# Second attention: head outputs kept as 64-row parts that GpSimd adds, and an output projection with half the products

## The chip, the cores and the metric

The kernel runs on one core of one Trainium2 chip. The metric is the device time in microseconds (us) of one execution; the median of several runs is quoted. The engines of the core are TensorE (PE, the matrix unit; PEld is its weight load), VectorE (DVE), ScalarE (ACT) and GpSimd (POOL), each with its own instruction queue, in order; SyncE (SP) starts the transfers. They meet only through semaphores.

## What is computed

Four sequences of 512 tokens with 128 features pass through an embedding, a first attention, a feed-forward layer with product keys, a second attention and a layer with 16 experts. Only the second attention is changed. Its reference, cut to the core (8 heads of 64, 4 sequences here):

```python
q = hidden_states @ w_q          # (B, S, 128) @ (128, 512)
k = hidden_states @ w_k
v = hidden_states @ w_v
s = jnp.einsum('qhd,khd->qhk', q / sqrt(64), k)
e = jnp.exp(s - max(s))
attn = einsum('khf,qhk->qhf', v, e) / e.sum(-1)
out = attn.reshape(B, S, 8 * 64) @ w_out + b_out      # w_out: (512, 128)
h = h + out
```

The input of the attention is the layer norm of `h`.

## The kernel before, in words

**Values in two parts.** The products with the exponentials use a 32-bit format of reduced precision (`fp32r`), so each value is kept as a high part and a low part, the rest. For the values the two lie side by side: `mD.v` has 128 columns a head, 64 of the high part and 64 of the low part. The product `pv` of a head therefore gives 128 rows in a PSUM bank (4 or 5, by turns): rows 0 to 63 are the high part's share of the output and rows 64 to 127 the low part's share, and the output of the head is their sum. `outT` copies this bank as it is to `oT1[:, g, :]`, g being the head. The sum is left to the projection: `wo1` holds the 64 rows of each head's output weights twice, so one product over 128 rows adds the two shares.

**The loop over units.** One sequence has 32 units (`UNITS`), 8 heads (`hd = s // 4`) times 4 tiles of 128 queries (`j = s % 4`). Each engine runs a loop of steps s over them, shifted against each other:

- TensorE in step s: logits of unit s into one of three banks, transposes (`expT`) of the normalised exponentials of unit s-3, and `pv` of unit s-8. The first `pv` of a head waits for the low parts of all four of its units.
- VectorE in step s: row maximum of unit s, reciprocal of the row sum of unit s-1, and the low part (`expT_lo`) of the transposed exponentials of unit s-4.
- ScalarE in step s: exponential of unit s, high part (`expT_hi`, a cast) of unit s-3, and, where s is 12, 16, ... 40, `outT` of head (s-12)/4, queued behind the cast and ahead of the next exponential. The copy for the last three heads (steps 32, 36 and 40) comes after the last exponential.
- GpSimd in `normalise`, one after the other: exponentials of a unit times the reciprocal (L381).

The last units drain the pipeline. In that time VectorE makes the statistics and the scaling of the next layer norm, GpSimd its `rstd` (`rstd_step`, L371), TensorE the transposes (L1174), ScalarE their copy (L453).

**Between sequences.** `heads1(b + 1, b)` makes queries (4 products of 512 columns, L1451), keys (8, L1451) and values (4, L1454) of the next sequence in four banks by turns; ScalarE evicts the high parts (L655, L656, L658, L660) and VectorE the low parts (L1077, L1079, L1083, L1087). A query bank holds two heads, so ScalarE evicts it in two instructions of 64 rows, rows 0 to 63 (L655) and rows 64 to 127 (L656). Between keys and values stands `project1(b)`, the projection of the sequence before: for each of 4 tiles 8 products of 128 x 128 (L1232), one for each head, and one for the bias (L1233). It waits until all heads' outputs are in SBUF. VectorE then adds the bank to `h` (`residual`, L774).

**The last sequence.** Its attention is followed directly by `project1`. Inside it, after tiles 0 and 2, TensorE transposes the layer norms of the second and third sequence for the experts (`transpose_early`). For these, VectorE runs `layer_norm(lnE, 1, ...)` and `layer_norm(lnE, 2, ...)`, and GpSimd the `rstd_step` of each, which nothing on GpSimd precedes once the normalisations are over.

**Order.** All orders are written out by hand in the engine blocks; there is no planner. `ots` counts the outputs copied, `proj` the projections, `pv` the units of products, `nr` the normalisations.

Of the kernel before, what the change touches and what calls it, by code (L numbers as in the profile page):

```python
# [13 lines left out]
def tower(nc, x_idx, val_idx, num_rows, mask_idx, event_table, value_table, tok_w1, tok_b1, tok_w2b2,  # L14
# [4 lines left out]
    ALU, ACT, AX = mybir.AluOpType, mybir.ActivationFunctionType, mybir.AxisListType  # L19
    ds = bass.ds  # L20

    P = 128
    B, S, D = 4, 512, 128
    TPB = S // P
# [3 lines left out]
    H = 8  # L28
    UNITS = H * TPB
# [3 lines left out]
    DH1 = 64  # L33
# [23 lines left out]
    with ExitStack() as ctx:  # L57
# [3 lines left out]
        def sem(name):  # L61
            return ctx.enter_context(nc.semaphore(name))

        bank = [ctx.enter_context(nc.psum_tensor(f"bank{i}", [P, 512], F32))[:, :] for i in range(2)]
# [142 lines left out]

        sD = Scope()
        mD = AttentionMemory("a1", sD, 2)
        oT1 = sD.sb("oT1", [P, H, S])  # L210
        wo1 = sD.sb("wo1", [P, H, D])
        wq1 = wd_t[:, 0:512]
        QP = H // 2
        NP1 = QP + H + TPB
# [85 lines left out]
        affT_ps, affT_sb, gT_rdy, gN_ps, gN_rdy = sem("affT_in_psum"), sem("affT_in_sbuf"), sem("gT_ready"), sem("gN_in_psum"), sem("gN_ready")  # L300
        hid_ps, hid_sb, y_ps, y_add, b2_ps = sem("hid_in_psum"), sem("hid_ready"), sem("y_in_psum"), sem("y_added"), sem("b2_in_psum")
        seq_done = sem("sequence_done")
        y0_sb, ld_wo1 = sem("y0_in_sbuf"), sem("ld_wo1")

        block = ctx.enter_context(nc.Block())
# [3 lines left out]
        def _(sp):  # L309
# [25 lines left out]
            sp.dma_start(wk1, a1_wk).then_inc(ld_a1, 16)  # L335
            sp.dma_start(wv1, a1_wv).then_inc(ld_a1, 16)
            sp.wait_ge(ffn_add, NT)
            sp.dma_start(wo1[:], a1_wo.rearrange("p (h d) -> p h d", h=H)).then_inc(ld_wo1, 16)
            sp.dma_start(w1_flat, moe_w1).then_inc(ld_moe, 16)
            sp.dma_start(w2_flat, moe_w2).then_inc(ld_moe, 16)  # L340
            for n, b in enumerate((1, 2, 3, 0)):
# [7 lines left out]
        def _(pool):  # L349
# [19 lines left out]
            def rstd_step(ln, i, n):  # L369
                pool.wait_ge(ln.var, i + 1)  # L370
                nc.gpsimd.tensor_tensor(rstd[:, 0:n], veps[:, 0:n], mhalf[:, 0:n], ALU.pow).then_inc(ln.rstd, 1)  # L371

            def normalise(a, b, early_ln=None):
                m = a.mem
                for s in range(UNITS):
                    if early_ln is not None and s == UNITS - 7:
                        rstd_step(early_ln, b + 1, TPB)
                    pool.wait_ge(a.rc, b * UNITS + s + 1)
                    if s >= 3:
                        pool.wait_ge(a.tr, b * UNITS + s - 2)  # L380
                    nc.gpsimd.tensor_tensor(m.en[:, s % 3, :], m.e[:, s % 3, :],  # L381
                                            m.rrec[:, s % 4:s % 4 + 1].to_broadcast([P, S]),
                                            ALU.mult).then_inc(a.nr, 1)
# [57 lines left out]
            with pool.Fori(0, B - 1) as b:  # L441
                normalise(a1, b)
                rstd_step(lnD, b + 1, TPB)
            normalise(a1, B - 1)
            with pool.Fori(0, B) as b:
                rstd_step(lnE, b, TPB)


# [1 line left out]
        def _(act):  # L450
# [5 lines left out]
            def attention(a, b, next_ln=None, n=None, dst=None, tail=None, early_ln=None):  # L456
# [19 lines left out]

                def outT(g):
                    act.wait_ge(a.pv, b * UNITS + TPB * a.group * (g + 1))
                    nc.scalar.copy(a.oT[:, g, :], bank[4 + g % 2]).then_inc(a.ots, 1)

                for s in range(UNITS + 9):
                    if s == UNITS - 3 and early_ln is not None:
# [685 lines left out]
        def _(pe):  # L1168
# [56 lines left out]

            def project(a, b, wo, bo, beside=None):

                pe.wait_ge(a.ots, b * a.groups + a.groups)
                for j in range(TPB):
                    dst = bank[6][:, j * D:(j + 1) * D]  # L1230
                    for g in range(a.groups):
                        mm(dst, a.oT[:, g, j * P:(j + 1) * P], wo(g), start=(g == 0), stop=False)  # L1232
                    last = mm(dst, ones[0:1, :], bo, start=False, stop=True)  # L1233
                    if j == TPB - 1:
                        last.then_inc(a.proj, 1)
                    elif beside is not None:
                        beside(j)
# [365 lines left out]
```

## Time and profile before

| | |
|---|---|
| median of 3 runs | 1234.35 us (1233.3 to 1235.46) |
| the profiled execution | 1238.24 us, its span 1236.1 us |
| PE, PEld busy | 85%, 67% |
| DVE, ACT, POOL busy | 82%, 56%, 39% |
| granted TensorE clock, mean | 0.945 |
| second attention, from the first logits to the last projection | about 796 to 1095 us of the span |

Busy shares are means over stages with different limits, so each stage is read by itself. A TensorE matrix product in 32 bits appears as two instructions in the records, and their busy times overlap. The granted clock is a share of full speed, 1.00 being 2.4 GHz and 0.50 being 1.2 GHz. In the rows, an arrow after the idle time names what ended it.

### The profile page before, as it was taken

The page shows a single profiled execution, that of the slowest core. Times are in us where ns is not written, and L with a number is a line of the kernel's source. Part 1 is how long each engine was busy: PE and PEld are TensorE (multiplying, and loading weights), DVE is VectorE, ACT ScalarE, POOL GpSimd, SP SyncE. Part 2 cuts the span into 40 slices and gives each one's busy share as a digit, 9 for nine tenths or more (in the row PEclk, how much of TensorE's full clock was granted, in tenths as well). Part 3 has the DMA queues.
Part 4 walks back from the last instruction along what each step waited for, and adds up shares of the span by engine and source line. Part 5 has one row for each costly group of instructions (what it writes and reads, how often), then busy time and mean ns, then how long its engine had stood idle before and what let it go on. Part 6 is the DMA issues. An engine that isn't in the chain of part 4 may idle for free.

```text
span 1236.1 us, 24014 instructions
## 1 busy us (share of the span) xinstructions
PE 1053.2 (85%) x7816; PEld 832.9 (67%) x7816; DVE 1014.7 (82%) x3131; ACT 690.9 (56%) x1481; POOL 481.6 (39%) x459
## 2 busy tenths in 40 slices
PE   5598887879859888888898887798898988989997
PEld 4466655667548787877887787385675756767675
DVE  6797888979799999999999982696785976944787
ACT  2696868879443443444434431595684966826332
POOL 6671643708415334346333432171460724600000
PEclk9698898998879999999999988899999999979999
DMA  4310000000000000000000001100000000000000
GB/s 111 108 59 1 1 0 0 0 0 1 1 1 2 2 2 1 2 2 2 2 2 2 1 2 38 82 2 1 0 0 0 0 0 1 2 1 1 1 15 19
DMA packets 6424, 14.36 MB, mean 12 GB/s; under 512 B 1855, under 2 KB 4482, under 8 KB 5762
## 3 DMA queue, kind: packets, MB, share of 16 engines
q1 hardware_dynamic: 5314, 11.16, 2.6%
q0 software_dynamic: 1024, 2.10, 0.7%
q8 instruction: 49, 0.80, 0.3%
q14 instruction: 37, 0.30, 0.1%
HBM read 12.20 MB, written 1.05 MB: 11 GB/s over the span
## 4 chain that ended last, share of the span: by engine, by line
issue 34%; DVE 27%; PE 24%; POOL 7%; ACT 5%; DVEq 1%; POOLq 0%; DMA 0%; SPq 0%; ACTq 0%
PE quad L1498 5%; POOL a_en L381 5%; PE bank L1493 5%; DVE w_v L1002 4%; DVE i L919 4%; DVE a_negmax L738 3%; PE quad L1396 3%; PE bank L1339 2%; PE bank L1407 2%; DVE one_u L1008 2%; POOL wu L362 2%; PE bank L1376 2%; DVE bi L940 2%; DVE pair_s L924 1%; DVE b L930 1%
## 5 line engine op out<-in xcount | busy, mean ns | idle before, releaser
L381 POOL TENSOR_TENSOR a_en<-a_e,a_rrec 128x512 f32<-128x512 f32 x256 | 265.3, 1040 | 296.8 <-DVE a_rrec L745 290.8
L465 ACT ACTIVATE a_e<-bank,a_negmax 128x512 f32<-128x512 f32 x256 | 176.8, 691 | 52.5 <-DVE a_negmax L738 44.9
L738 DVE TENSOR_REDUCE a_negmax<-bank 128x1 f32<-128x512 f32 x256 | 174.6, 685 | 20.8 <-PE bank L1265 12.7
L407 POOL TENSOR_TENSOR vals<-relu_in,g_sb 128x512 f32<-128x512 f32 x80 | 126.0, 1616 | 154.0 <-DVE one_u L1008 116.1
L1201 PE MATMUL quad<-a_eT,a_v 128*128 128x512 f32 x512 | 178.4, 440 | 7.4 <-DVE a_eT L751 7.4
L1376 PE MATMUL bank<-xnT,wd 128*128 128x128 f32 x1024 | 138.9, 293 | 34.4 <-ACT relu_in L570 34.2
L1376 PEld LDWEIGHTS bank<-xnT,wd 128*128 128x128 f32 x1024 | 128.6, 203 | 42.8 <-ACT relu_in L570 42.5
L1189 PE MATMUL quad<-ident,a_en 128*128 128x128 f32 x704 | 114.7, 288 | 11.4 <-POOL a_en L381 10.9
L1407 PE MATMUL bank<-wu,vals 128*128 128x128 f32 x1024 | 119.7, 279 | 4.8 <-issue 4.8
L751 DVE TENSOR_TENSOR a_eT<-quad,a_eT 128x512 fp32r<-128x512 f32 x176 | 120.4, 684 | 4.0 <-ACT a_eT L474 3.3
L1407 PEld LDWEIGHTS bank<-wu,vals 128*128 128x128 f32 x1024 | 118.4, 196 | 4.9 <-issue 4.9
L1189 PEld LDWEIGHTS quad<-ident,a_en 128*128 128x128 f32 x704 | 87.6, 146 | 50.2 <-POOL a_en L381 32.9
L474 ACT CAST a_eT<-quad 128x512 fp32r<-128x512 f32 x176 | 102.3, 581 | 7.9 <-PE quad L1189 7.4
L1201 PEld LDWEIGHTS quad<-a_eT,a_v 128*128 128x128 f32 x512 | 81.9, 195 | 21.7 <-DVE a_eT L751 14.4
L570 ACT ACTIVATE relu_in<-bank 128x512 f32<-128x512 f32 x128 | 73.2, 593 | 37.5 <-PE bank L1376 36.9
L1433 PE MATMUL bank<-a_kT,a_qT 128*128 128x512 f32 x256 | 81.1, 403 | 9.6 <-DVE a_v L1087 6.9
L1498 PEld LDWEIGHTS quad<-wu,hidT 128*128 128x128 f32 x512 | 67.0, 192 | 31.0 <-issue 27.6
L1396 PEld LDWEIGHTS quad<-w_v,one_u 128*128 128x128 f16 x2048 | 66.2, 98 | 21.8 <-DVE one_u L1008 13.6
L1396 PE MATMUL quad<-w_v,one_u 128*128 128x64 f16 x2048 | 71.1, 195 | 11.3 <-DVE one_u L1008 9.6
L606 ACT COPY g_sb<-quad 128x512 f32<-128x512 f32 x16 | 9.4, 587 | 125.4 <-PE quad L1396 125.4
L681 ACT ACTIVATE hidT<-bank,b1e 128x512 f32<-128x512 f32 x64 | 44.0, 687 | 60.8 <-PE bank L1493 60.5
L1008 DVE TENSOR_TENSOR one_u<-iota_u,uv 128x2048 f16<-128x2048 f16 x64 | 74.1, 1216 | 0.0
(225 smaller groups left out, 2051.8 us busy)
## 6 DMA issues: line engine op xcount, KB each, us to landing
wd<-in_pk_down SPq DMA_DIRECT2D x1, 2048.0 KB, 8.1
wu<-in_pk_up SPq DMA_DIRECT2D x1, 2048.0 KB, 12.6
wu<-in_moe_w SPq DMA_DIRECT2D x2, 1024.0 KB
out<-h SPq DMA_DIRECT2D x4, 256.0 KB, 2.3
wd<-in_num_rows SPq DMA_DIRECT2D x1, 512.0 KB
q_st<-in_pk_wqT SPq DMA_DIRECT2D x1, 512.0 KB, 6.0
q_st<-in_pk_keys SPq DMA_DIRECT2D x1, 512.0 KB, 7.6
wd<-in_a_wk SPq DMA_DIRECT2D x1, 512.0 KB
```

The lines of the kernel that those rows point to most:

```text
L381: nc.gpsimd.tensor_tensor(m.en[:, s % 3, :], m.e[:, s % 3, :], m.rrec[:, s % 4:s % 4 + 1].to_broadcast([P, S]), ALU.mult).then_inc(a.nr, 1)
L407: nc.gpsimd.tensor_tensor(*weigh_args(t, c, k, g_sb[:, slot, :])).then_inc(vals_pool, 1)
L465: nc.scalar.activation(m.e[:, s % 3, :], bank[LOGITS[s % 3]][:, :], ACT.Exp, bias=m.negmax[:, s % 4:s % 4 + 1], accum_out=m.rowsum[:, s % ...
L474: nc.scalar.copy(m.eT[:, hd % 2, 0, :, j * P:(j + 1) * P], bank[ET[s % 3]].rearrange("p (c n) -> p c n", c=TPB)).then_inc(a.hi, 1)
L738: V.tensor_reduce(m.negmax[:, s % 4:s % 4 + 1], bank[LOGITS[s % 3]][:, :], AX.X, ALU.max, negate=True).then_inc(a.mx, 1)
L751: V.tensor_tensor(part[:, 1], bank[ET[s % 3]].rearrange("p (c n) -> p c n", c=TPB), part[:, 0].bitcast(F32), ALU.subtract).then_inc(a.lo, 1)
L1189: last = tp(bank[ET[s % 3]][:, c * P:(c + 1) * P], m.en[:, s % 3, c * P:(c + 1) * P], ident[:])
L1201: last = mm(bank[4 + g % 2], m.v[:, c, hd, :], m.eT[:, hd % 2, part, c, :], start=(hd % a.group == 0 and c == 0 and part == 0), stop=(hd % ...
L1376: last = mm(bank[g % 2][:, q * P:(q + 1) * P], wd[:, IG * g + q, :], xnT_tile(t), start=True, stop=True)
L1396: made = mm(quad[:, 2 * (c % 2) + i // half_pair, cols], one_u[:, pair // 2, :, pair % 2], w_v[:, pair // 2, k, :, :, pair % 2].rearrange( ...
L1407: last = mm(bank[6][:, 0:D], vals[:, v, :], wu[:, v, :], start=(v == 0), stop=(v == NV - 1))
L1498: last = mm(bank[2 + e % 2][:, j * D:(j + 1) * D], hidT[:, e % 2, j * P:(j + 1) * P], w2e[:, e, :], start=True, stop=True)
```

## The change

The output of a pair of heads is kept as one tile of 128 rows, with head 2p in rows 0 to 63 and head 2p+1 in rows 64 to 127, after the two shares have been added. ScalarE copies each head's bank in two instructions of 64 rows: the high part's share to `o_parts[rows, pair % 2, 0, :]` and the low part's to `o_parts[rows, pair % 2, 1, :]`, where `rows` is the half that belongs to the head; so for an even head the second copy reads rows 64 to 127 and writes rows 0 to 63, and for an odd head the first reads rows 0 to 63 and writes rows 64 to 127. GpSimd adds the two parts of a pair into `oT1[:, pair, :]`. The additions of the first two pairs stand in its loop, ahead of the normalisation of units 18 and 26, those of the last two behind it. ScalarE waits before the first copies of the third and fourth pair for the addition two pairs back. The projection has 4 products a tile instead of 8, with weights that are no longer doubled, and waits for the additions. On GpSimd the last sequence's two additions stand between the first `rstd_step` of the experts' layer norms and the others.

```diff
-        oT1 = sD.sb("oT1", [P, H, S])
-        wo1 = sD.sb("wo1", [P, H, D])
+        oT1 = sD.sb("oT1", [P, H // 2, S])
+        wo1 = sD.sb("wo1", [P, H // 2, D])
+        o_parts = sD.sb("o_parts", [P, 2, 2, S])
...
+            def add_parts(b, pair):
+                pool.wait_ge(a1.ots, b * H + 2 * pair + 2)
+                nc.gpsimd.tensor_tensor(oT1[:, pair, :], o_parts[:, pair % 2, 0, :], o_parts[:, pair % 2, 1, :],
+                                        ALU.add).then_inc(o_added, 1)
+
+            def last_parts(b):
+                for pair in range((UNITS - 1 - 10) // (2 * TPB), H // 2):
+                    add_parts(b, pair)
...
+                    if a is a1 and s >= 10 + 2 * TPB and (s - 10) % (2 * TPB) == 0:
+                        add_parts(b, (s - 10) // (2 * TPB) - 1)
                     pool.wait_ge(a.rc, b * UNITS + s + 1)
...
                 normalise(a1, b)
                 rstd_step(lnD, b + 1, TPB)
+                last_parts(b)
             normalise(a1, B - 1)
-            with pool.Fori(0, B) as b:
+            rstd_step(lnE, 0, TPB)
+            last_parts(B - 1)
+            for b in range(1, B):
                 rstd_step(lnE, b, TPB)
...
-                    nc.scalar.copy(a.oT[:, g, :], bank[4 + g % 2]).then_inc(a.ots, 1)
+                    if a is a0:
+                        nc.scalar.copy(a.oT[:, g, :], bank[4 + g % 2]).then_inc(a.ots, 1)
+                    else:
+                        if g >= 4 and g % 2 == 0:
+                            act.wait_ge(o_added, b * (H // 2) + g // 2 - 1)
+                        rows = slice(g % 2 * DH1, (g % 2 + 1) * DH1)
+                        nc.scalar.copy(o_parts[rows, g // 2 % 2, 0, :], bank[4 + g % 2][0:DH1, :])
+                        nc.scalar.copy(o_parts[rows, g // 2 % 2, 1, :], bank[4 + g % 2][DH1:P, :]).then_inc(a.ots, 1)
...
-                pe.wait_ge(a.ots, b * a.groups + a.groups)
+                if a is a0:
+                    pe.wait_ge(a.ots, b * a.groups + a.groups)
+                else:
+                    pe.wait_ge(o_added, b * (H // 2) + H // 2)
                 for j in range(TPB):
                     dst = bank[6][:, j * D:(j + 1) * D]
-                    for g in range(a.groups):
+                    for g in range(a.groups if a is a0 else H // 2):
                         mm(dst, a.oT[:, g, j * P:(j + 1) * P], wo(g), start=(g == 0), stop=False)
```

## Rows read from the trace of the kernel before

**Rows 1.** Busy time in stretches: start:end, length, busy us by engine, clock, DMA.
```profile
840.00:848.00 8.00, 6.03 (x23) 4.38 (x22) 4.05 (x16) 2.39 (x5) 1.08 (x2) 0.79 0.00 0
918.00:926.00 8.00, 5.73 (x31) 4.04 (x29) 5.42 (x19) 4.25 (x9) 2.93 (x3) 1.00 0.00 0
953.00:997.00 44.00, 41.38 (x233) 32.59 (x234) 40.80 (x93) 39.69 (x98) 32.00 (x31) 1.00 0.00 0
```
**Rows 2.** Instructions in time order (start, us, engine, line): TensorE's logits, steps 10 and 16.
```profile
965.61 0.63 PE L1433 MATMUL bank<-a_kT,a_qT 128*128 128x512 f32 x2
...
973.74 0.62 PE L1433 MATMUL bank<-a_kT,a_qT 128*128 128x512 f32 x2
```
**Rows 3.** The same view, ScalarE, steps 16, 17 and 20 of the third sequence.
```profile
975.22 0.69 ACT L465 ACTIVATE a_e<-bank,a_negmax 128x512 f32<-128x512 f32 x1
975.89 0.57 ACT L474 CAST a_eT<-quad 128x512 fp32r<-128x512 f32 x1
976.36 0.60 ACT L479 COPY oT<-quad 128x512 f32<-128x512 f32 x1
976.84 0.71 ACT L465 ACTIVATE a_e<-bank,a_negmax 128x512 f32<-128x512 f32 x1
...
980.74 0.69 ACT L465 ACTIVATE a_e<-bank,a_negmax 128x512 f32<-128x512 f32 x1
```
**Rows 4.** The same view, VectorE, steps 18 and 19.
```profile
978.15 0.69 DVE L751 TENSOR_TENSOR a_eT<-bank,a_eT 128x512 fp32r<-128x512 f32 x1
978.76 0.68 DVE L738 TENSOR_REDUCE a_negmax<-bank 128x1 f32<-128x512 f32 x1
```
**Rows 5.** The same view, ScalarE's 64-row instructions: feed-forward layer, then query evictions.
```profile
530.12 0.26 ACT L597 COPY uv<-bank 64x128 f16<-64x128 f16 x1
530.27 0.28 ACT L598 COPY psp<-bank 64x128 f16<-64x128 f16 x1
530.57 0.26 ACT L597 COPY uv<-bank 64x128 f16<-64x128 f16 x1
...
930.84 0.59 ACT L655 ACTIVATE a_qT<-quad 64x512 fp32r<-64x512 f32 x1
...
931.44 0.59 ACT L656 ACTIVATE a_qT<-quad 64x512 fp32r<-64x512 f32 x1
...
932.06 1.07 ACT L658 CAST a_kT<-bank 128x512 fp32r<-128x512 f32 x2
```
**Rows 6.** Between sequences: first query eviction, residual; projection products by group, 780 to 1110.
```profile
927.18 0.59 ACT L655 ACTIVATE a_qT<-bank 64x512 fp32r<-64x512 f32 x1 [0.27 <-PE bank L1451]
...
948.22 0.69 DVE L774 TENSOR_TENSOR h<-h,bank 128x512 f32 x1 [8.19 <-PE bank L1233]
...
L1232 PE MATMUL bank<-wo,oT 128*128 128x128 f32 x256 | 32.3, 279 | 0.8 <-ACT oT L479 0.8
```
**Rows 7.** Instructions in time order: one normalisation on GpSimd.
```profile
978.15 1.04 POOL L381 TENSOR_TENSOR a_en<-a_e,a_rrec 128x512 f32<-128x512 f32 x1 [0.33 <-DVE a_rrec L745]
```
**Rows 8.** Line L407, GpSimd, feed-forward layer: shortest, median, longest ns.
```profile
L407 POOL TENSOR_TENSOR vals<-relu_in,g_sb x80: 1476/1550/2094, 368.3 to 759.2; 128x512 f32<-128x512 f32 x80
```
**Rows 9.** Instructions in time order: end of the last sequence.
```profile
1083.03 1.12 DVE L721 TENSOR_SCALAR xn<-h,mv,rstd 128x128 f32<-128x128 f32 x4 [1.19 <-POOL rstd L371]
1084.01 0.58 ACT L479 COPY oT<-quad 128x512 f32<-128x512 f32 x1 [2.47 <-PE quad L1201]
...
1085.70 1.01 POOL L371 TENSOR_TENSOR rstd<-veps,mhalf 128x4 f32<-128x4 f32 x1 [2.78 <-DVE veps L714]
...
1092.28 0.66 PE L1174 MATMUL bank<-ident,xn 128*128 128x128 f32 x4
...
1095.18 0.69 DVE L774 TENSOR_TENSOR h<-h,bank 128x512 f32<-128x512 f32 x1 [6.26 <-PE bank L1233]
```
**Rows 10.** The last eight `pv` products of the first and second sequence.
```profile
844.34 3.68 PE L1201 MATMUL quad<-a_eT,a_v 128*128 128x512 f32 x8
...
924.20 2.09 PE L1201 MATMUL quad<-a_eT,a_v 128*128 128x512 f32 x8
```

More of the change, by code:

```diff
@@ L302, in tower @@
         seq_done = sem("sequence_done")
+        o_added = sem("a1_parts_added")
         y0_sb, ld_wo1 = sem("y0_in_sbuf"), sem("ld_wo1")
@@ L337, in _ @@
             sp.wait_ge(ffn_add, NT)
-            sp.dma_start(wo1[:], a1_wo.rearrange("p (h d) -> p h d", h=H)).then_inc(ld_wo1, 16)
+            sp.dma_start(wo1[:], a1_wo.rearrange("p (h d) -> p h d", h=H // 2)).then_inc(ld_wo1, 16)
             sp.dma_start(w1_flat, moe_w1).then_inc(ld_moe, 16)
@@ L1586 @@
         "a1_wv": g["L1_attn_w_v"],
-        "a1_wo": c(np.broadcast_to(g["L1_attn_w_out"].reshape(8, 1, 64, P), (8, 2, 64, P))
-                   .transpose(1, 2, 0, 3)).reshape(P, 8 * P),
+        "a1_wo": c(g["L1_attn_w_out"].reshape(4, P, P).transpose(1, 0, 2)).reshape(P, 4 * P),
         "a1_bo": g["L1_attn_b_out"][None],
```

## The prediction

> **What bounds the kernel now.** I read the page's busy shares first, then the busy time of each engine in chosen stretches, and then, because the shares of a stretch are too alike to name a limit, the instructions in order of time. In a steady stretch of the second attention TensorE is busy 94%, VectorE 93% and ScalarE 90% of 44 us, and GpSimd 73% [rows 1]: no engine has much room, so a new piece of ScalarE work inside the loop can't be costed at nothing. What sets one step is seen from start to start. Before head outputs are copied, TensorE starts its logits every (973.74 - 965.61) / 6 = 1.355 us [rows 2], or 5.42 us for the four steps of a head. Once they are copied, four steps take 980.74 - 975.22 = 5.52 us between two exponentials [rows 3]. The longer period is a chain through ScalarE and VectorE: cast at 975.89, copy of the head's output at 976.36, next exponential only at 976.84 [rows 3], behind it its cast and VectorE's low part at 978.15, row maximum at 978.76 [rows 4], two steps of VectorE more, and the exponential at 980.74 [rows 3]. Cast to exponential is 0.95 us there, of which the copy is 0.48. So the copy lies on the path, and TensorE has only 0.10 us a head to spare. Between sequences it is otherwise: VectorE has evicted the keys and then waits 8.19 us for TensorE's projection before it can add the residual [rows 6].
>
> **The change part by part.** (1) Projection products. The second attention's 4 sequences x 4 tiles x 8 = 128 products took 32.3 us of TensorE, 0.252 each [rows 6]. Half go: 16 x 0.252 = 4.04 us a sequence. In the three inner projections they are on the path. VectorE's wait of 8.19 us would still be 4.15, so no other work is late in its place, and the whole 4.04 counts: 3 x 4.04 = 12.1 us gained.
>
> (2) The second copy of each head, in the loop. Five of a sequence's eight copies (after steps 12, 16, 20, 24 and 28) have an exponential queued behind them; the sixth to eighth fall into the drain. The price isn't the duration but the distance to the next start. Copies of all 128 rows follow each other, and let the next instruction start, after 0.47 to 0.48 us although they last 0.60 [rows 3]. But the new ones take 64 rows and change rows, and the trace has such pairs: L655 (rows 0 to 63) to L656 (rows 64 to 127) is 0.60 us, and L656 to the next instruction on all rows is 0.62 [rows 5]. The small copies say the same: two on the same rows start 0.15 apart, and the step to the other rows takes 0.30, the whole duration of 0.28 [rows 5]. So a ScalarE instruction that starts at another row than the one before it gets no overlap. In those pairs read rows and written rows change together; in the new copies they don't. For an even head the first copy reads and writes from row 0, the second reads from row 64 and writes from row 0: cast to exponential is 0.47 + 0.60 + 0.62 = 1.69, or +0.74 on 0.95. For an odd head the first reads from 0 and writes from 64, the second from 64 to 64: if a change of either side costs the overlap, 0.60 + 0.60 + 0.62 = 1.82, +0.87. With three even and two odd heads in the loop that is 3 x 0.74 + 2 x 0.87 = 3.96 us a sequence, 15.8 us in all. I take it, since these rows have the same engine, row counts and columns. The bounds: 20 x 0.48 = 9.6 us if they overlap like full copies, and nothing if ScalarE had cover after all. Nothing absorbs it, since the added time stands in series in the chain above; TensorE's 5.42 us stays below.
>
> What the Trainium skill says is weighed here. The row shows that the overlap is lost when the rows change. The page "ScalarE: Activation LUTs" (section "What ACT_TABLE_LOAD costs") gives an instruction without a pointer operand 186 ns + 0.833 ns a column, and an overlap of about 93 ns back to back; for 512 columns that is an estimate of 0.52 us a copy, 10.4 us for twenty, and the whole sum would then come out near -2 us.
>
> (3) The second copy outside the loop. The copies of heads 5 and 6 stand before casts and waits with room (ScalarE is busy 4.25 of 8 us there [rows 1]): nothing, and up to 0.6 us each without that cover. That of head 7 stands before the first query eviction, which now starts 0.27 us after the old copy's end, when TensorE's product is there [rows 6]. A second one ends 0.60 later and L655 follows 0.02 behind, so it is 0.35 us late, and VectorE, which paces the query part, with it: 3 x 0.35 = 1.05 us lost.
>
> (4) GpSimd's additions. Their price isn't in the trace. Below stands 1.04 us, a product with one streamed operand [rows 7]; above, 1.48 to 1.55 us, a product of two [rows 8]. I take 1.04, the same contiguous form, and keep 1.55. Two come in the loop at steps 18 and 26, ahead of a normalisation, on which TensorE's transposes wait. GpSimd idles about 0.33 us before each [rows 7], so the normalisation is 0.7 us late (1.3 at the high price), three steps ahead of the ScalarE cast that needs its transpose; the cast itself has moved 0.74 or more by then. I cost it at nothing, and at 0.3 us each (2.4 us) if that cover is gone. The wait ahead of the addition is for a copy that ScalarE issued before the exponential that GpSimd waits for anyway, and ScalarE's new wait, two pairs back, is for an addition some ten steps old. The other two additions of an inner sequence come after its rstd step and ten microseconds before the projection: hidden.
>
> (5) The last projection has no cover. The old copy starts at 1084.01 [rows 9]. Now the second one ends at 1085.20, the addition runs to 1086.31, and only then come the rstd steps that were queued behind it on GpSimd; the third sequence's ran at 1085.70, before any need of the projection [rows 9]. The layer norms on VectorE, and the transposes that stand inside the projection, hang on them. New: rstd to 1087.32; scaling of the second sequence from 1087.42; from the start of that scaling to the end of the next rstd it was 1085.70 + 1.01 - 1083.03 = 3.68 [rows 9], so 1091.10; scaling 1.1 plus gaps to 1092.32; then from transposes to residual it was 1095.18 - 1092.28 = 2.90 [rows 9], less 4 x 0.252, 1.89. Residual at 1094.2 instead of 1095.18: 0.9 us gained, not 4.04, and 0.4 at the high price. What was late in products is now late in layer norms.
>
> (6) Half the output weights are loaded; the load lands long before the first projection needs it. Nothing.
>
> Sum: -12.1 + 15.8 + 1.05 - 0.9 = **+3.8 us**. Against the profiled execution (1238.24 us, a span of 1236.1 and 2.1 around it) that is 1242.0; its time lies 3.9 above the median of the runs, so I put the same difference on the median: 1234.35 + 3.8 = 1238.2 us.
>
> **The rivals.** (A) The new copies overlap like full ones: 9.6 us instead of 15.8, and head 7's delays only 0.11 us: -12.1 + 9.6 + 0.3 - 1.0 = -3.2, 1231.1 us, faster. For it speaks that every full copy does so; against it, every change of rows in the trace. The page named above gives this side too, about 1232. (B) Only the written rows count: even heads +0.48, odd heads +0.75, 11.8 us; the sum is -0.2, 1234.2, no change. Only the read rows: 20 x 0.74 = 14.8, +2.8, 1237.1. Rows that change both can't tell them apart. (C) ScalarE's part is covered, because TensorE sets the step: then all that is gained stays, up to -12.1 - 0.9 + 0.2, near 1221.5. The 5.52 against 5.42 us speaks against it, as in a covered loop the period would not rise at the first copy. It decides if the first part of the chain can run ahead. (D) The TensorE clock. At the end of the first sequence it was granted 0.79, and at the second's end 1.00 [rows 1]; the same eight products took 3.68 and 2.09 us [rows 10], so the first is at 1.2 GHz for most of them and the second at 2.4. A drop costs 1.6 us a drain; two of four drains have it now, so this moves the sum by up to 3.2 us either way, and with TensorE less busy in the loop (5.42 of 6.3 us) more likely up: 1241.4. The change does what it says; the products and the copies can simply be counted.
>
> **How the numbers follow.** Chances: the forecast (either side, or read rows alone, +2.8 to +3.8) 0.50; A 0.17; B, written rows alone, 0.13; C in whole or for the greater part 0.07; D, or additions that push the loop, well above the forecast, 0.13. The measurement of this kernel tells some 0.2% (2.5 us) from no change. Slower by more: most of the forecast's 0.50, where a clock drop less can still take it under, 0.39, plus D's 0.13, makes 0.52. Within: 0.11 of the forecast, 0.10 of B, 0.05 of A, 0.26. Faster: 0.22. The range leaves out C and the tail of D: from A with a little clock, 1230.5, to 3.8 + 3.2 + 0.9 for additions, 1242.5.
>
> **What would show it.** In the profile after: two 64-row copies whose starts are 0.60 apart, with 0.60 to the exponential; four steps of 6.2 to 6.4 us in place of 5.52, and TensorE with gaps of some 0.8 us a head; projection tiles of 1.4 us in place of 2.4; in the last one, two waits of TensorE for xn. Starts 0.48 apart and a head of 6.0 us would be A; a head that stays at 5.5 would be C and make the prediction plainly wrong; a head near 6.0 with 0.60 only behind odd heads would be B. Normalisations pushed so far that TensorE's transposes wait for them and casts for these would show part 4 wrong.

## The result, and the profile after

The changed kernel takes 1246.07 us (1244.58 to 1247.79), the kernel before beside it 1234.9 us (1233.3 to 1235.62): a ratio of 1.0093, with a 95% interval of 1.0073 to 1.0113, or 11.2 us more. The forecast was 3.8 more with 1242.5 as the upper end: slower, as said, but by three times the size.

The profiled execution after took 1247.37 us, with a span of 1245.6, against 1238.24 and 1236.1. Both spans taken apart at the same events, from the first exponential of the second attention on:

| stage | before, us | after, us | difference | the prediction's |
|---|---|---|---|---|
| four loops, first to last exponential | 164.1 | 179.2 | +15.1 | +15.8 |
| three drains, last exponential to the next heads' products | 26.6 | 31.7 | +5.1 | 0 |
| three stretches of heads' products with the projection, to the values | 65.65 | 56.0 | -9.6 | -11.05 |
| values to next exponential, three times | 20.8 | 20.8 | 0 | 0 |
| last exponential to the last residual | 21.1 | 24.3 | +3.2 | -0.9 |
| residual to the end | 140.9 | 140.8 | -0.1 | 0 |

That is +13.6 against +3.8 (the rows are rounded). What lies ahead of the first exponential, which the change doesn't touch, took 4.1 us less in this execution after (792.74 against 796.86), so the spans differ by 9.5; the medians say 11.2.

The same stretches and groups of the profile after. First the busy time in stretches (start:end, length, busy us of PE, PEld, DVE, ACT, POOL, clock, DMA): the third sequence's loop, the second sequence's drain, the last projection.

```profile
955.00:999.00 44.00, 40.07 (x223) 30.48 (x222) 38.94 (x88) 41.69 (x100) 33.33 (x32) 1.00 0.00 0
925.00:929.00 4.00, 3.92 (x12) 3.01 (x13) 0.61 (x2) 0.59 (x1) 0.00 (x0) 0.58 0.00 0
1094.00:1104.00 10.00, 10.00 (x41) 8.43 (x40) 3.08 (x16) 1.17 (x2) 1.01 (x1) 0.50 0.00 0
```

In the loop ScalarE is now the busiest engine (41.69 of 44 us; it was 39.69 [rows 1]), and TensorE and VectorE have lost some. The second line has TensorE just behind the drain at a granted clock of 0.58, where it was 1.00 [rows 1]; the third has it at 0.50 in the last projection, which stood at 1.00 before:

```profile
1084.70:1095.20 10.50, 10.40 (x80) 9.40 (x80) 1.91 (x12) 1.17 (x2) 1.01 (x1) 1.00 0.01 2
```

ScalarE in time order (start, us, engine, line), for an even head and for an odd one; the answer to [rows 3].

```profile
970.25 0.58 ACT L490 CAST a_eT<-quad 128x512 fp32r<-128x512 f32 x1
970.71 0.58 ACT L501 COPY o_parts<-quad 64x512 f32<-64x512 f32 x1
971.31 0.58 ACT L502 COPY o_parts<-quad 64x512 f32<-64x512 f32 x1
971.91 0.69 ACT L481 ACTIVATE a_e<-bank,a_negmax 128x512 f32<-128x512 f32 x1
...
976.46 0.58 ACT L490 CAST a_eT<-quad 128x512 fp32r<-128x512 f32 x1
977.06 0.58 ACT L501 COPY o_parts<-quad 64x512 f32<-64x512 f32 x1
977.66 0.58 ACT L502 COPY o_parts<-quad 64x512 f32<-64x512 f32 x1
978.26 0.69 ACT L481 ACTIVATE a_e<-bank,a_negmax 128x512 f32<-128x512 f32 x1
```

The even head's cast is followed by a copy after 0.46 and by the others after 0.60 each; the odd head has 0.60 three times. Cast to exponential is 1.66 and 1.80 us in place of 0.95. A head takes 978.26 - 971.91 = 6.35 us for 5.52.

GpSimd, VectorE and TensorE in time order, the drain of the second sequence; the brackets are idle time and what ended it.

```profile
922.90 1.26 POOL L377 TENSOR_TENSOR oT<-o_parts 128x512 f32<-128x512 f32 x1
922.96 2.05 DVE L744 TENSOR_SCALAR xn<-h,mv,rstd 128x128 f32 x4
925.06 0.66 PE L1197 MATMUL bank<-ident,xn 128*128 128x128 f32 x4 [2.90 <-DVE xn L744]
925.74 3.63 PE L1224 MATMUL quad<-a_eT,a_v 128*128 128x512 f32 x8
```

The same TensorE row in the kernel before:

```profile
923.52 0.66 PE L1174 MATMUL bank<-ident,xn 128*128 128x128 f32 x4 [1.96 <-DVE xn L721]
```

Here is the part that no step of the prediction had. The addition of the third pair begins 0.06 us ahead of the layer norm's scaling on VectorE, and four scalings take 2.05 us. Undisturbed they take 1.11 to 1.12 [rows 9]. TensorE waits for them for 2.90 us in place of 1.96, and its next eight products take 3.63 us for 2.09 [rows 10].

The inner projection (TensorE, one tile and the next), then the last one, with GpSimd ahead of it and the residual behind it.

```profile
943.34 1.16 PE L1258 MATMUL bank<-wo,oT 128*128 128x128 f32 x8
944.43 0.48 PE L1259 MATMUL bank<-bo,ones 1*128 1x128 f32 x2
944.84 1.16 PE L1258 MATMUL bank<-wo,oT 128*128 128x128 f32 x8
```

```profile
1091.18 1.26 POOL L377 TENSOR_TENSOR oT<-o_parts 128x512 f32<-128x512 f32 x1 [4.90 <-ACT o_parts L502]
...
1092.59 1.74 PE L1258 MATMUL bank<-wo,oT 128*128 128x128 f32 x8 [2.69 <-POOL oT L377]
...
1095.89 1.91 PE L1258 MATMUL bank<-wo,oT 128*128 128x128 f32 x8
...
1098.45 2.08 PE L1258 MATMUL bank<-wo,oT 128*128 128x128 f32 x8
...
1104.76 0.69 DVE L797 TENSOR_TENSOR h<-h,bank 128x512 f32<-128x512 f32 x1 [6.33 <-PE bank L1259]
```

An inner tile takes 944.84 - 943.34 = 1.50 us; in the last projection the same eight records take 1.74 to 2.08 us instead of 1.16, and from the first product to the residual it is 12.17 us. No wait for xn stands in it: TensorE, at half its clock, is late behind everything else.

### The profile page after: what moved, and what is told of

Its sections match the earlier page's. It is cut to its first block, busy times and chain, and to the rows that moved or that the text cites. A ratio compares the mean times of both kernels' runs of the same rounds, so it can differ in the third digit from the quotient of the medians.

```text
span 1245.6 us, 23813 instructions
## 1 busy us (share of the span) xinstructions
PE 1046.8 (84%) x7688; PEld 820.1 (66%) x7688; DVE 1021.8 (82%) x3131; ACT 712.7 (57%) x1513; POOL 501.2 (40%) x475
## 4 chain that ended last, share of the span: by engine, by line
issue 35%; DVE 27%; PE 23%; POOL 9%; ACT 4%; DVEq 1%; POOLq 1%; DMA 0%; SPq 0%; ACTq 0%
POOL a_en L394 5%; PE quad L1524 5%; PE bank L1519 4%; DVE w_v L1025 4%; DVE i L942 4%; DVE a_negmax L761 3%; PE quad L1422 3%; PE bank L1433 2%; DVE one_u L1031 2%; PE bank L1365 2%; POOL wu L364 2%; DVE bi L963 2%; PE bank L1402 1%; DVE pair_s L947 1%; DVE b L953 1%
## 5 line engine op out<-in xcount | busy, mean ns | idle before, releaser
L1402 PE MATMUL bank<-xnT,wd 128*128 128x128 f32 x1024 | 136.0, 290 | 35.4 <-ACT relu_in L593 35.3
L1402 PEld LDWEIGHTS bank<-xnT,wd 128*128 128x128 f32 x1024 | 126.0, 200 | 43.5 <-ACT relu_in L593 43.1
L1212 PE MATMUL quad<-ident,a_en 128*128 128x128 f32 x704 | 116.1, 290 | 10.9 <-POOL a_en L394 10.4
L1422 PEld LDWEIGHTS quad<-w_v,one_u 128*128 128x128 f16 x2048 | 66.1, 98 | 21.1 <-DVE one_u L1031 13.3
```

What stands on the lines that cost most here:

```text
L1212: last = tp(bank[ET[s % 3]][:, c * P:(c + 1) * P], m.en[:, s % 3, c * P:(c + 1) * P], ident[:])
L1402: last = mm(bank[g % 2][:, q * P:(q + 1) * P], wd[:, IG * g + q, :], xnT_tile(t), start=True, stop=True)
L1422: made = mm(quad[:, 2 * (c % 2) + i // half_pair, cols], one_u[:, pair // 2, :, pair % 2], w_v[:, pair // 2, k, :, :, pair % 2].rearrange( ...
```

## The experiments

Each was run beside the kernel before on the same chip, so it is compared with that (its medians there were 1233.07 to 1236.62 us). The edits are cut to the lines that change. "Drain" is the time from the last exponential to the transposes of the next layer norm: 5.75 us before, 6.70 after, and 0.1 more in the last sequence of each kernel. "Last eight" are the `pv` products behind these transposes, 2.1 us at full clock; the four drains had 3.68, 2.09, 2.10, 3.40 before and 3.08, 3.63, 3.31, 2.11 after. What lies ahead of the first exponential is the same work in every kernel, yet it took 792.2 to 800.4 us in the thirteen profiled executions, and the granted clock over it was 0.95 in the shortest and 0.92 in the longest. So where the median and an expectation part, the time from the first exponential to the end is given too: 439.2 us before, 452.8 after.

### The copies: split alone, and with the rows kept

`e3_split_copy`, the kernel before with this alone (in the second attention; the first keeps its one copy):

```diff
-nc.scalar.copy(a.oT[:, g, :], bank[4 + g % 2]).then_inc(a.ots, 1)
+nc.scalar.copy(a.oT[0:DH1, g, :], bank[4 + g % 2][0:DH1, :])
+nc.scalar.copy(a.oT[DH1:P, g, :], bank[4 + g % 2][DH1:P, :]).then_inc(a.ots, 1)
```

> The kernel before, with one edit: the copy of a head's output in the second attention is made in two instructions, rows 0 to 63 and rows 64 to 127, to the same rows of the same tile. No additions on GpSimd, and the projection as before. Theory (the copies stand on the chain that sets the loop): cast to exponential 0.47+0.60+0.60=1.67 us in place of 0.95, 0.72 x 5 x 4 = 14.4 us, plus 0.35 at each of three boundaries and 0.6 in the last sequence: 16 us over the kernel before's 1234.9, 1250.9. The scaling takes 1.11 us, as nothing is added beside it. If the clock falls in the drains because TensorE is less busy in the loop, the last eight products take 3.6 us here too, up to 1254; if it falls because of the longer wait for xn, they do so no more often than in the kernel before. Rival (ScalarE has cover in the loop): 1235 to 1237.

Measured: 1250.04 us against 1233.07, ratio 1.0134 (1.0101 to 1.0167). A loop takes 44.49 us for 41.03, or 13.8 us for four, and the stretch of heads' products 22.20 for 21.87: +0.33 each, head 7's copy ahead of the first query eviction. Every drain is 5.75 us and all last eight take 2.1.

`e2_same_rows`, the changed kernel, in which each copy reads the rows that it writes, so that one of a head's two shares is copied twice and the other left out:

```diff
-nc.scalar.copy(o_parts[rows, g // 2 % 2, 0, :], bank[4 + g % 2][0:DH1, :])
-nc.scalar.copy(o_parts[rows, g // 2 % 2, 1, :], bank[4 + g % 2][DH1:P, :])
+nc.scalar.copy(o_parts[rows, g // 2 % 2, 0, :], bank[4 + g % 2][rows, :])
+nc.scalar.copy(o_parts[rows, g // 2 % 2, 1, :], bank[4 + g % 2][rows, :])
```

> The changed kernel, but both copies of a head read the same 64 rows that they write (rows 0 to 63 for an even head, 64 to 127 for an odd one), so the part of the low values is wrong and only the time counts. Theory (overlap is lost only where the first row of what is read or written changes between two ScalarE instructions): for an even head nothing changes, cast to exponential 0.47+0.48+0.48=1.42 us in place of 1.66; for an odd head 0.60+0.48+0.60=1.68 in place of 1.80. In the loop that is 3x0.24+2x0.12=0.96 us a sequence less, 3.8 in all: 1242.3 against 1246.1. Rival (instructions of 64 rows never overlap with anything): spacings of 0.60 stay, 1246. Rival (a copy out of a bank that was just read is slow): only the second spacing stays at 0.60.

ScalarE in time order in this kernel, even head and odd head:

```profile
971.45 0.58 ACT L490 CAST a_eT<-quad 128x512 fp32r<-128x512 f32 x1
971.92 0.58 ACT L501 COPY o_parts<-quad 64x512 f32<-64x512 f32 x1
972.39 0.58 ACT L502 COPY o_parts<-quad 64x512 f32<-64x512 f32 x1
972.87 0.69 ACT L481 ACTIVATE a_e<-bank,a_negmax 128x512 f32<-128x512 f32 x1
...
977.42 0.58 ACT L490 CAST a_eT<-quad 128x512 fp32r<-128x512 f32 x1
978.02 0.58 ACT L501 COPY o_parts<-quad 64x512 f32<-64x512 f32 x1
978.51 0.58 ACT L502 COPY o_parts<-quad 64x512 f32<-64x512 f32 x1
979.11 0.69 ACT L481 ACTIVATE a_e<-bank,a_negmax 128x512 f32<-128x512 f32 x1
```

The starts are 0.47, 0.47 and 0.48 apart where all stay at row 0, and 0.60, 0.49, 0.60 where only the first and last change rows. In the profile after, an even head's second copy changes only the row that it reads from, an odd head's first one only the row that it writes to, and both start after 0.60. So in all these pairs of 64 rows by 512 columns a change of the first row on either side costs the overlap, some 0.13 us a start. The loop took 43.83 us for 44.80, as worked out. The time itself, 1247.42 us, ratio 1.0098 (1.0068 to 1.0129), missed its expectation of 1242.3. The profiled execution shows no loss where the edit is: from the first exponential to the end it took 448.7 us, 4.1 less than the change's 452.8, of which the loops are 3.9; the drains' last eight (3.25, 2.10, 2.91, 3.56) and the last exponential to the residual (25.5 us for 24.3) move it by little in sum. What took the gain back in this execution was the stretch ahead of the first exponential, 797.5 us for 792.7, which the edit doesn't touch. The other five executions were not profiled, so for the median it stays open.

### The projection: half the products alone

`e4_half_products`, the kernel before, with four of the eight heads left out of the second attention's projection:

```diff
-for g in range(a.groups):
+for g in range(a.groups if a is a0 else H // 2):
```

> The kernel before, with one edit: the second attention's projection multiplies only the first four heads, 4 products a tile in place of 8 (so half of the sum is missing); copies and everything else as before. Theory (the inner projections are wholly on the path): as in the changed kernel's trace a tile takes 1.50 us in place of 2.40, 3.6 us a sequence; three inner ones 10.7, and the last one up to 3.6, where the transposes between its tiles may hold it up: 1220.5 to 1223 against 1234.9. Rival (part of the gain is given back at once because something else is late, or through the clock): more than 1225.

Measured: 1219.93 us against 1233.07, ratio 0.9894 (0.9858 to 0.9931). Heads to values is 18.30 us for 21.87, so 3.57 a sequence: a tile takes 1.50 us where it took 2.40. The last stretch is 16.1 us for 21.1: 3.6 are the projection's (6.87 for 10.44) and 1.3 the clock of its last eight (2.09 for 3.40).

### The meeting of addition and scaling

`e1_add_after_scaling`, the changed kernel:

```diff
 rstd_step(lnD, b + 1, TPB)
+pool.wait_ge(lnD.xn, b + 2)
 last_parts(b)
...
 rstd_step(lnE, 0, TPB)
+pool.wait_ge(lnE.xn, 1)
 last_parts(B - 1)
```

> The changed kernel, but GpSimd's additions of the last two pairs wait until VectorE has made the layer norm's scaling (xn). Theory (the addition and the scaling hold each other up): the four scalings of 128 columns take 1.11 us again in place of 2.05, the transposes come 5.75 us after the last exponential in place of 6.70, four times, so at least 3.8 us less than the changed kernel's 1246.1, about 1242.3. If the low clock in the drains comes from TensorE's longer wait for xn, the last eight products of values take 2.1 us again in the drains where they took 3.6, up to 1.5 us each more, down to 1238. Rival (the clock falls because TensorE is less busy in the loop): those products stay at 3.6 us though the wait is short again, and the time stops at 1242. Rival (the scaling is slow for another reason): no change from 1246.

VectorE and TensorE in time order, the second sequence's drain:

```profile
922.57 1.12 DVE L746 TENSOR_SCALAR xn<-h,mv,rstd 128x128 f32 x4
...
923.75 0.66 PE L1199 MATMUL bank<-ident,xn 128*128 128x128 f32 x4 [1.97 <-DVE xn L746]
924.42 2.09 PE L1226 MATMUL quad<-a_eT,a_v 128*128 128x512 f32 x8
```

Measured: 1240.57 us against 1233.07, ratio 1.005 (1.0034 to 1.0066), against 1.0093 for the change. The scaling is back at 1.12, every drain at 5.76 and all last eight at 2.1. The loops stay at 44.80. The last projection still runs at 0.50, 12.0 us long, after a wait of 2.69.

`e6_add_beside` puts such an addition into the kernel before, once a sequence, where nobody reads its result; `e7_product_beside` does it with a product that streams one operand:

```diff
+def beside_scaling(b):
+    pool.wait_ge(a1.ots, b * H + 6)
+    nc.gpsimd.tensor_tensor(beside_t[:], oT1[:, 4, :], oT1[:, 5, :], ALU.add)
...
 rstd_step(lnD, b + 1, TPB)
+beside_scaling(b)
```

```diff
-    nc.gpsimd.tensor_tensor(beside_t[:], oT1[:, 4, :], oT1[:, 5, :], ALU.add)
+    nc.gpsimd.tensor_tensor(beside_t[:], oT1[:, 4, :], mhalf[:, 0:1].to_broadcast([P, S]), ALU.mult)
```

> The kernel before, and on GpSimd one addition of two 128x512 tiles (heads 4 and 5) into a tile that nobody reads, behind the rstd step at each sequence's end, where the changed kernel has its third pair's addition. Copies and projection as before. Theory (the addition and VectorE's scaling hold each other up): four scalings take 2.05 us in place of 1.11, the addition 1.26, the transposes come 6.7 us after the last exponential in place of 5.75: 4 x 0.94 = 3.8 us over the kernel before of the same chip; and if the longer wait lets the clock fall more often, up to 1.5 us more in each of the two drains that had it high: 3.8 to 7. Rival (something else in the changed drain slows the scaling): no change.

> The kernel before, and in the same place on GpSimd a product of one 128x512 tile with one column (read again for each element), as the normalisations are, into a tile that nobody reads. Theory (it is the second wide operand of the addition that meets VectorE's scaling): it takes 1.04 us, the scaling about 1.11 us, and the time is the kernel before's within 1 us. Rival (any GpSimd work beside the scaling slows it): scaling near 2.05 us and 3.8 us or more over the kernel before.

GpSimd and VectorE in time order, e6 first, whose first scaling stands apart from the other three, then e7.

```profile
924.08 1.26 POOL L444 TENSOR_TENSOR beside<-oT 128x512 f32<-128x512 f32 x1
924.14 1.28 DVE L729 TENSOR_SCALAR xn<-h,mv,rstd 128x128 f32 x1
```

```profile
923.56 1.04 POOL L444 TENSOR_TENSOR beside<-oT,mhalf 128x512 f32<-128x512 f32 x1
923.63 1.82 DVE L729 TENSOR_SCALAR xn<-h,mv,rstd 128x128 f32 x4
```

Measured: 1242.84 us (ratio 1.0038, 1.0016 to 1.0059) and 1240.1 us (1.0035, 1.0016 to 1.0054), both against 1235.19. One unread instruction a sequence, on an engine that was idle, costs 4 to 8 us, by the ratios or the medians. The scaling doesn't run slower throughout, it stands still at its start: in e6 the first of the four ends at 925.42, 0.08 us after the addition's end at 925.34, and the other three then take 0.26 each, 2.05 in all. In e7 GpSimd is done at 924.60, and (924.60 - 923.63) + 0.08 + 3 x 0.26 = 1.83, measured 1.82. The second operand was not what mattered, against what I expected of e7; only how long GpSimd's instruction is.

The Trainium skill describes such a thing on its page "SBUF — State Buffer", section "Who interferes with whom", with "SBUF: two separate sides": VectorE and GpSimd share a pair of ports, an exclusive lock that whoever starts first holds for the whole instruction, for VectorE operations in a two-port mode or with two SBUF inputs. These traces agree with the lock; which of the two conditions the scaling meets, no run here shows. It also fits that VectorE's low part, with one input from PSUM, kept its 0.67 to 0.69 us beside the additions and normalisations of the loop in the profile after.

### The last projection

`e5_rstd_first` is e1 with the next `rstd_step` ahead of the very last addition:

```diff
-last_parts(B - 1)
-for b in range(1, B):
+add_parts(B - 1, 2)
+rstd_step(lnE, 1, TPB)
+add_parts(B - 1, 3)
+for b in range(2, B):
     rstd_step(lnE, b, TPB)
```

> The kernel of the run with the additions after the scaling (e1, 1240.6 us), and in the last sequence GpSimd makes the second sequence's rstd before the addition of the last pair in place of after it. In e1 the last projection waited 2.7 us for that addition, then ran at a granted clock of 0.50, a tile taking 2.8 us, with the residual 12.0 us after its start. Theory (that low clock comes with the wait, not with the order on GpSimd): the transposes inside the projection no longer wait for xn, but the clock is as low, so the last projection still takes 11 us or more, and the time falls by 0 to 1 us, 1240. Rival (my prediction's: the layer norms queued behind the addition hold the projection): it takes 7.8 - 1.0 = 6.8 us, 4 to 5 us less than e1, 1236.

Measured: 1241.24 us against 1235.19, ratio 1.0033 (1.0012 to 1.0054). The rstd step, which the prediction held to be late, is early now, at 1085.04, and the projection takes 12.25 us all the same, at 0.50. So the layer norms queued behind the addition are not what makes it long. The new order brings a second meeting: the addition now starts at 1086.94 beside the second sequence's scaling, whose four take 2.13 us from 1086.16 on, here with VectorE started first.

`e9_changed_filled` is the changed kernel in which TensorE doesn't stand idle: transposes of the identity into an unused bank, 24 ahead of the wait in each drain, 22 ahead of the last projection's wait. `e10_before_filled` is the kernel before with 16 in each drain. The edit of e9:

```diff
+def fill(n):
+    for i in range(n):
+        tp(bank[6][:, i % TPB * P:(i % TPB + 1) * P], ident[:], ident[:])
...
 if s == UNITS + 3 and next_ln is not None:
+    pe.wait_ge(a.ex, b * UNITS + UNITS)
+    fill(24)
...
+if isinstance(b, int):
+    fill(22)
 pe.wait_ge(o_added, b * (H // 2) + H // 2)
```

> The changed kernel, and TensorE makes transposes of the identity into bank 6, which nobody reads, where it would stand still: 24 in each drain ahead of its wait for xn (2.9 us idle), 22 ahead of the last projection (2.7 us idle). Theory (the clock falls after a wait of TensorE): the last eight products of values take 2.1 us in all four drains (3.1, 3.6, 3.3, 2.1 in the changed kernel's trace), and the last projection runs at a granted clock of 1.00, a tile taking 1.50 us in place of 2.8; the meeting of addition and scaling stays, transposes 6.7 us after the last exponential. 3.7 + 4 = up to 8 us less than the changed kernel's 1246, 1238 to 1241, where my prediction was plus that meeting. Rival (the clock comes from something else, or the added instructions cost as much as they save): 1245 or more.

> The kernel before with such transposes, 16 in each drain ahead of the wait for xn (2.0 us idle). In its trace two drains of four had the low clock (3.68 and 3.40 us for eight products in place of 2.1). Theory: 2.1 in all four, and up to 3 us less than the kernel before on the same chip, 0 to 3. Rival: no difference in the drains, 0 or slower.

TensorE in time order at the end of e9, and the busy time of its last projection:

```profile
1093.36 2.56 PE L1196 MATMUL bank<-ident 128*128 128x128 f32 x22
1096.13 1.16 PE L1266 MATMUL bank<-wo,oT 128*128 128x128 f32 x8 [0.20 <-POOL oT L377]
...
1098.42 0.63 PE L1201 MATMUL bank<-ident,xn 128*128 128x128 f32 x4 [0.72 <-DVE xn L744]
...
1102.21 0.63 PE L1201 MATMUL bank<-ident,xn 128*128 128x128 f32 x4 [0.35 <-DVE xn L744]
```

```profile
1096.00:1104.00 8.00, 6.80 (x48) 5.82 (x48) 3.56 (x17) 1.17 (x2) 2.06 (x3) 1.00 0.00 0
```

Measured: e9 1243.77 us against 1236.62, ratio 1.0055 (1.0036 to 1.0074), so 7.2 us slower where the change was 11.2. Its expectation, 1238 to 1241, was missed by the median, but from the first exponential to the end the profiled execution took 444.9 us, 7.9 less than the change's and what was forecast; the stretch ahead of it, 800.4 us, was the longest of all. e10 1234.37, ratio 0.998 (0.9961 to 0.9999), 2 us better at most, on the edge of what can be told. In e9 the addition and xn come as late as in the change (drain 6.70), yet the clock is 1.00, the eight records take 1.16 again, all last eight 2.1, and last exponential to residual 20.1 us for 24.3. At full clock the two waits for xn that the prediction had named do appear, 0.72 and 0.35 us.

Over the profiles of all these kernels the pattern is the same. Of 24 unfilled drains with the transposes some 5.8 us after the last exponential, 4 had their last eight at low clock (2.9 us or more), two in the kernel before and two in e4; of 16 with them after 6.45 to 6.8 us, 12 had; of 12 filled ones, none. It isn't the emptier loop: e1, e3 and e5 have that, and none of their 12 drains was at low clock. Why 4 of the 24 fell all the same, and 4 of the 16 didn't, stays open.

Ahead of the last projection the wait alone doesn't settle how long the low clock lasts. Behind waits of 2.6 to 2.7 us it took 12.0 to 12.25 us at 0.50 in the change, e1, e2 and e5, and 10.44 us at 1.00 behind 1.35 (e3) and 0.8 (before, e6, e7). But in e8, below, TensorE waits 2.69 us too, its grant falls inside the projection and comes back, and 8.43 us are enough:

```profile
1070.00:1078.00 8.00, 8.00 (x47) 6.95 (x48) 3.03 (x16) 1.17 (x2) 1.02 (x1) 0.79 0.00 0
```

What made the difference, no run here shows.

### A version that keeps the gain

`e8_moved_by_dma`: ScalarE copies each bank once, all 128 rows, as before; four transfers a pair, started by SyncE, sort the shares to their rows, and GpSimd adds behind them, later in the loop and behind the scaling. The last pair of the last sequence, for which no time is left, keeps its 64-row copies, with the second sequence's `rstd_step` ahead of its addition, as in e5. `e11_dma_filled` is e8 with 16 and 22 of the fillers.

```diff
-nc.scalar.copy(o_parts[rows, g // 2 % 2, 0, :], bank[4 + g % 2][0:DH1, :])
-nc.scalar.copy(o_parts[rows, g // 2 % 2, 1, :], bank[4 + g % 2][DH1:P, :]).then_inc(a.ots, 1)
+nc.scalar.copy(o_stage[:, g // 2 % 2, g % 2, :], bank[4 + g % 2]).then_inc(a.ots, 1)
...
+for head in range(2):
+    for part in range(2):
+        sp.dma_start(o_parts[head * DH1:(head + 1) * DH1, pair % 2, part, :],
+                     o_stage[part * DH1:(part + 1) * DH1, pair % 2, head, :]).then_inc(o_moved, 16)
```

> The changed kernel with ScalarE's price taken away: it copies each head's bank once, all 128 rows, as the kernel before does, and transfers sort the shares into the 64-row parts (four of 128 KB a pair), which GpSimd adds at steps 22 and 30 and behind the scaling; only the last pair of the last sequence is copied in two instructions of 64 rows. The rstd of the second sequence stands ahead of that last addition. Theory (all that the change lost in the loop was the second copy): 41.05 us from the first to the last exponential as in the kernel before, in place of 44.8, tiles of 1.50 us in the inner projections: -10.7 us there, last sequence between -1.5 and +2.5 by its clock: 1222 to 1227 on a chip where the kernel before takes 1233 to 1235. Rival (the additions in the loop or the transfers disturb it as well): more than 41.5 us a loop, and no gain or less than 5 us.

> The kernel with shares sorted by transfers (e8, 1223.2 us), with 16 such transposes in each drain and 22 ahead of the last projection, where TensorE waited 2.7 us and its clock fell in the middle of it (eight products of a tile 1.9 us in place of 1.1). Theory: clock 1.00 through the last projection, which falls from 8.4 us to about 7, and fewer low drains: 1220 to 1222. Rival: same as e8 within 1 us, 1223.

ScalarE in time order in e8, and the group of its transfers (KB each, median us from issue to landing):

```profile
963.58 0.58 ACT L511 CAST a_eT<-quad 128x512 fp32r<-128x512 f32 x1
964.05 0.60 ACT L528 COPY o_stage<-quad 128x512 f32<-128x512 f32 x1
964.52 0.71 ACT L502 ACTIVATE a_e<-bank,a_negmax 128x512 f32<-128x512 f32 x1
```

```profile
o_parts<-o_stage SPq DMA_DIRECT2D x60, 128.0 KB, 2.4
```

Measured: e8 1223.16 us against 1235.19, ratio 0.9907 (0.9877 to 0.9937); e11 1223.11 against 1236.62, ratio 0.9875 (0.9852 to 0.9899). The loop is 41.2 to 41.6 us, cast to exponential 0.94, drain 5.76, heads to values 18.30. The move is as far off the path as the half of the projection was on it, and the gain of e4 is kept almost whole: 12 us below the kernel before and some 23 below the change. The fillers' share in e11 is within the intervals, and its expectation, 1220 to 1222, was missed. In the trace the last projection ran at 1.00 and took 6.90 us for 8.43, as forecast, but e8's drains had no low clock to lose, and 16 fillers made them 6.05 us for 5.76.

## Why the prediction was wrong, point by point

**What bounds the kernel: right.** ScalarE's chain set the loop; e3 lengthens it by the copies alone, and the loop follows. One label was wrong: the first head's copy stands at 970.85, so steps 10 to 16 don't lie wholly before the copies [rows 2]. TensorE's starts show it only after step 16, and 5.42 us stands as its own pace.

**(1) Inner projections: the place right, the size 13% too large.** All of it was on the path, but a sequence gave 21.87 - 18.30 = 3.57 us in e4, or 0.89 a tile, not 1.01: 10.7 us instead of 12.1. The step took the group's busy time through its count [rows 6]. That includes some 0.27 us a tile that doesn't shrink with the count (a tile's products are busy 2.05 us for eight and 1.16 for four, so 0.22 for each product and 0.27 beside them).

**(2) Copies in the loop: right.** 15.1 us measured, 15.8 forecast; 1.66 and 1.80 us from cast to exponential, forecast 1.69 and 1.82. Rivals A, B and C all fell with it, B by the row starts of the profile after and of e2. The estimate made with the Trainium skill's page "ScalarE: Activation LUTs" (section "What ACT_TABLE_LOAD costs"), 10.4 us for twenty copies, falls too: the overlap that it states shows here between instructions on the same rows (0.58 us long, 0.47 apart) and not where the rows change (0.60 apart).

**(3) Head 7's copy: right.** 0.33 us each in e3; 0.35 was forecast.

**(4) GpSimd's additions: wrong, the first of the two steps that failed.** They were "costed at nothing" and, in the drain, called "hidden", because nobody waits for them. They take 1.26 us (16 of them, 1267 ns on the mean), between the two bounds. The two in the loop were indeed hidden: a loop is 0.3 us longer than e3's, which has none, and the row changes of the two odd heads make that. But the third pair's starts 0.06 us ahead of the scaling of the next layer norm, on another engine and another tile, and holds it up by 0.95 us. Three drains give 2.85 us. TensorE's wait grows to 2.90 us, and behind it the clock falls in all three inner drains, where it had fallen in one: their last eight take 10.0 us together for 7.9, +2.2, and with that the drains are at +5.1. That 2.2 is the difference of two executions, and which drains fall is partly chance, as the counts above show. e1 takes both away, e6 brings both into the kernel before.

**(5) The last projection: wrong, the second.** The forecast was 0.9 us less, with layer norms as the limit; it was 3.2 more. That the whole change came out slower, as forecast, is the loop's doing and not this step's. The order of the queue was read rightly, and the waits for xn are there once the clock is full (e9: 0.72 and 0.35 us). What the step missed is that a second copy and an addition ahead of the projection make TensorE wait 2.69 us, where it had waited 0.8 for the copy [rows 6], and that behind the first product, from 1093 on, its grant is 0.50. The projection takes 12.17 us from first product to residual; at full clock it is 1104.18 - 1096.13 = 8.05 in e9. So about 4.1 us are clock; 1.3 us of low clock in the last eight, which only the execution before had here (3.40 for 2.11), hide a part of it. With every stage at full clock the last stretch is 20.1 us in e9 and 19.7 in e10: 0.4 more, of which 0.95 is the meeting in the drain. Without clock and meeting the step's sign was right, at some -0.5 for -0.9.

**(D) The clock: right in kind, too cheap.** It was a rival with 1.6 us a drain and 3.2 us as its most, for an emptier loop. The emptier loop didn't do it (e1, e3, e5), a longer wait in the drain did (12 of 16 for 4 of 24, and none of 12 when it was filled), and the largest piece, the last projection, was not in the rival at all. That left the range 3.6 us short.

The terms as measured: loops +15.1, projections -10.7, head 7's copies +1.0, the meeting +2.85, the clock behind it +2.2, the last stretch +3.2. Their sum is +13.65, the table's +13.6 within rounding.

## What to carry to other kernels

A piece of work that nobody waits for is hidden only if it also leaves its neighbours alone: look at what the other engines run in the very microsecond in which it will stand, VectorE's SBUF work above all where it is GpSimd's. Where a change makes TensorE wait longer, or in a new place, price the stretch behind the wait at both clock levels. And a trade of TensorE products for copies pays only if the copies find an engine with room: moved to transfers, the same idea is worth 12 us; put on ScalarE's chain it costs 11.

## What the runs showed of the hardware that was not expected

- A GpSimd instruction that starts 0.06 us ahead of VectorE's scaling (SBUF to SBUF, 128x128 in 32 bits) holds it until 0.08 us after its own end: 2.05 us in place of 1.11 beside an addition of 1.26 us, 1.82 beside a product of 1.04.
- A GpSimd addition of two contiguous 128x512 tiles in 32 bits takes 1.26 us; the product with one streamed operand 1.04.
- A ScalarE copy of 64 rows by 512 columns takes as long as one of 128 (0.58 and 0.60 us), and its successor starts 0.47 to 0.49 us later if neither the first row read nor the first row written changes, 0.60 if either does.
- After a wait of 2.69 us TensorE ran a whole projection of 12 us at 0.50 of its clock, although it was busy without a gap; with transposes that nobody reads in the wait it ran at 1.00 (e9). In e8 the same wait was followed by 8.4 us at 0.80 on the mean.
